# One block of cross attention and gated FFN on one core: another order of seven kinds of work in the steady loop

## Chip, core and metric

One core of a Trainium2 chip runs the whole program; nothing is shared with other cores. The metric is the device time of one execution in microseconds. Before the change three runs took 1298.39 to 1301.96 us, median 1300.64.

## What is computed

64 sequences of 128 tokens with 512 features, each with its own context of 128 tokens and 128 features:

```python
qh = layernorm(x).reshape(b, s, 4, 4, 32)            # 4 groups of 4 heads of 32
kh = vh = ctx.reshape(b, s, 4, 32)                   # 4 groups, keys = values
probs = softmax(einsum('bghsd,bgtd->bghst', qh, kh) / sqrt(32))
x = x + einsum('bghst,bgtd->bghsd', probs, vh).reshape(b, s, 512) @ Wc.T + bc
h = layernorm(x)
gate = gelu(qdot(h, w_gating[0])); ff1 = qdot(h, w_gating[1])   # fp8 inputs, 512 -> 2048
x = x + qdot(gate * ff1, w_linear)                              # fp8 inputs, 2048 -> 512
```

The attention needs float32 accuracy, the FFN's matmuls take fp8 inputs.

## The kernel before

The 64 sequences are worked on in 16 groups of four (R = 4; s is a sequence, s % 4 its place). There is no scheduler: each engine has one function in which its instructions stand in a fixed order, and semaphores (a wait for a count) connect the engines. So what is written first is issued first, and an instruction that waits holds up all that follows it on its engine.

After a fill of ten steps the steady part runs over n = 0 to 15 (a "period"). Three groups are in work at once: group n (sequences f, ...) goes through the FFN, group n + 1 (b, ...) through output projection, residual and second normalization, group n + 2 (a, ...) through first normalization, query and key turning, scores and softmax. The last two periods have less to do: n = 14 has no group a, n = 15 has only the FFN.

A period has two stages. The first is a loop over m = 0 to 15. TensorE does `up(n, m)`: four matmuls for the gate (line 676) and four for the linear half (line 684); between them it does the products of `projection(b + m // 3, m % 3)` (line 642: hi part by hi part, hi by lo, lo by hi), the transposes of queries (533), keys (548) and quantized inputs (658), and `scores_for_max` (582), a first pass of scores only to get the maxima. VectorE multiplies gate and linear half (`gated`, line 892, "product m" below), does `residual` (adds the projection to x, line 869, then statistics 873 and their aggregate 877), `quantize` (883), the maxima (`maximum`, line 842, four for each sequence), `normed` (820), and the lo parts of queries and keys. ScalarE does `gelu` (438) and the copies out of PSUM. POOL does the reciprocal roots (`rstd_first`, `rstd_second`), the sum of x and the bias bc (`bias`, line 325) and the lo part of the quotient (`attn_low`, line 317).

The second stage is a loop over i = 0 to 3: TensorE does the four `scores(a + i, g)` (605), 16 down matmuls for sequence f + i (700) in four parts, `values(a + i - 1)` (619 denominators, 623 numerators), the rest of `scores_for_max`, and `maxima_turned` (592), a transpose of the maxima, which SP copies into the queries as one more row. ScalarE does `exp` (404), `reciprocal` (410 logarithm, 412 exponential), `attn_high` (418, the hi part of the quotient) and `ffn_out` (444). VectorE does the maxima, their copy (`maxima_turned`, 851), `divide` (the quotient: 855, 857, 863), `summed` (899, the output) and `norm_first` (810, 814, statistics of the input).

Waits that the change touches:

- `values(s)` waits for `attn_done` of sequence s - 1: numerator and denominator share two banks with the sequence before, whose quotient must have been read.
- `projection(s, 0)` waits for `x1_done` of sequence s - 1, set by the residual sum: all use one bank.
- the second half of `up(m)` waits for product m - 2, and so does `gelu(m)`: two banks and two gate tiles in turn.
- `scores(a, 0)` and `scores(a, 1)` use those banks next and wait for products 14 and 15.
- `divide(s)` waits, ahead of its last step, for `alo_done` of s - 1: there is one `attn` tile.
- the reciprocal of s waits for the quotient of s - 1; `attn_high(s)` for that of s.
- `exp(s, 2)` and `exp(s, 3)` wait for `values(s - 1)`: the ring of probabilities has six places.

Of the kernel before, what the change touches and what calls it, by code (L numbers as in the profile page):

```python
# [17 lines left out]
def build(nc, x, ctx_in, Wc, bc, w_gating, w_linear, out):  # L18
# [11 lines left out]
    R = 4  # L30
# [11 lines left out]
    with es:  # L42
# [113 lines left out]
        FILL = 2 * R  # L156
# [9 lines left out]
        def quad(q):  # L166
            return 0 <= q < NQ
# [121 lines left out]
        @block.gpsimd  # L289
        def _(pool):  # L290
            nc.gpsimd.memset(ident_f[:], 0.0).then_inc(c_pool, 1)
            nc.gpsimd.memset(neg_half[:], -0.5).then_inc(c_pool, 1)
            pool.wait_ge(c_pool, 2)
            nc.gpsimd.affine_select(out=ident_f[:], in_=ident_f[:], compare_op=ALU.not_equal, fill=1.0,
                                    base=0, pattern=[[-1, P]], channel_multiplier=1).then_inc(c_pool, 1)
            for i in range(2):
                nc.gpsimd.memset(kbd[i][:].rearrange("p j g t -> p (j g t)").bitcast(F32), 0.0).then_inc(c_pool, 1)

            def rstd_first(s):
                i = s % R  # L300
                pool.wait_ge(mv1_done, s + 1)
                nc.gpsimd.tensor_scalar(ve1[:, i:i + 1], mv1[:, i, 1:2], EPS, None, ALU.add).then_inc(ve1_done, 1)
                pool.wait_ge(ve1_done, s + 1)
                nc.gpsimd.tensor_tensor(rstd1[:, i:i + 1], ve1[:, i:i + 1], neg_half[:], ALU.pow).then_inc(rstd1_done, 1)  # L304

            def rstd_second(s):
                i = s % R
                pool.wait_ge(mv2_done, s + 1)
                nc.gpsimd.tensor_scalar(ve2[:, i:i + 1], mv2[:, i, 1:2], EPS, None, ALU.add).then_inc(ve2_done, 1)  # L309
                pool.wait_ge(ve2_done, s + 1)  # L310
                nc.gpsimd.tensor_tensor(rstd2[:, i:i + 1], ve2[:, i:i + 1], neg_half[:], ALU.pow).then_inc(rstd2_done, 1)

            def attn_low(s):
                pool.wait_ge(ahi_done, s + 1)
                if s >= R:
                    pool.wait_ge(proj_done, s - R + 1)
                nc.gpsimd.tensor_tensor(attn_lo[s % R][:], attn[:], attn_hi[s % R][:].bitcast(F32),  # L317
                                        ALU.subtract).then_inc(alo_done, 1)

            def bias(s):  # L320
                if s == 0:
                    pool.wait_ge(bc_in, 16)
                x_ready(pool, s)
                pool.wait_ge(xn_done, s + 1)
                nc.gpsimd.tensor_tensor(x_of(s), x_of(s), bc_rows[:], ALU.add).then_inc(xb_done, 1)  # L325

            def load_gating(k):
                mat, c = k // KC, k % KC
                pool.dma_start(wg8[:, mat, c, :], w_gating[mat, c * P:(c + 1) * P, :]).then_inc(wg_in, 16)

            def load_linear(c):
                pool.dma_start(wl8[:, 4 * c:4 * c + 4, :],
                               w_linear[512 * c:512 * c + 512, :].rearrange("(m p) d -> p m d", p=P)).then_inc(wl_in, 16)

            rstd_first(0)
            rstd_first(1)
            for j in range(STEPS):
                if filled(j + 2):
                    rstd_first(j + 2)
                if filled(j):  # L340
                    bias(j)
                    load_gating(j)
                if filled(j - 3) and j - 3 < 6:
                    attn_low(j - 3)
                if first_quad(j - 4):
                    rstd_second(j - 4)
                if j >= FILL:
                    rstd_first(j)
                    load_linear(2 * (j - FILL))
                    load_linear(2 * (j - FILL) + 1)  # L350
            for n in PERIODS:
                a, b = (n + 2) * R, (n + 1) * R
                for m in range(MC):
                    if quad(n + 1) and m in (0, 1):
                        attn_low(b + 2 + m)
                    if quad(n + 2) and m in (3, 6):
                        rstd_first(a + 2 + m // 6)
                    if quad(n + 1) and m in (3, 6, 9, 12):
                        rstd_second(b + m // 3 - 1)
                for i in range(R):  # L360
                    if quad(n + 2):
                        if i >= 2:
                            attn_low(a + i - 2)
                        bias(a + i)
                    if quad(n + 3) and i >= 2:
                        rstd_first(a + R + i - 2)

        @block.scalar
        def _(act):
# [77 lines left out]
            for j in range(STEPS):  # L447
                if filled(j):
                    queries_hi(j)
                if filled(j + 1):  # L450
                    keys_hi(j + 1)
                if first_quad(j - 6):
                    turned(j - 6)
                if filled(j - 2):
                    exp(j - 2, 0)
                    exp(j - 2, 1)
                if filled(j):
                    keys_turned(j)
                if j == 2:
                    for c in range(J):  # L460
                        weights_hi(c)
                if filled(j - 3):
                    reciprocal(j - 3)
                if filled(j - 2):
                    exp(j - 2, 2)
                if first_quad(j - 5):
                    widen(j - 5)
                if filled(j - 3) and j - 3 < 6:
                    attn_high(j - 3)
                if filled(j - 2):  # L470
                    exp(j - 2, 3)
            reciprocal(FILL - 1)
            for n in PERIODS:
                a, b, f = (n + 2) * R, (n + 1) * R, n * R
                if n == 0 or (n > 0 and quad(n + 1)):
                    nc.scalar.preload_act_table_set(GELU)
                for m in range(MC):
                    if quad(n + 1) and m in (0, 1):
                        attn_high(b + 2 + m)
                    if quad(n + 2) and m in (2, 5, 8, 11):  # L480
                        queries_hi(a + m // 3)
                    if quad(n + 2) and m in (0, 3, 6, 9):
# [13 lines left out]
                for i in range(R):  # L496
                    if quad(n + 2):
                        exp(a + i, 0)
                        exp(a + i, 1)
                        if i >= 2:  # L500
                            attn_high(a + i - 2)
                    if quad(n) and i >= 1:
                        ffn_out(f + i - 1)
                    if quad(n + 2):
                        exp(a + i, 2)
                        if i >= 1:
                            reciprocal(a + i - 1)
                        exp(a + i, 3)
                if quad(n):
                    ffn_out(f + R - 1)  # L510
                if quad(n + 2):
                    reciprocal(a + R - 1)

        @block.tensor
        def _(pe):
# [227 lines left out]
            for n in PERIODS:  # L743
# [21 lines left out]
                for i in range(R):  # L765
                    if quad(n + 2):
                        scores(a + i, 0)
                        scores(a + i, 1)
                        if i < 3:
                            maxima_turned(a + i + 1)  # L770
                    if quad(n):
                        down(f + i, 0)
                    if quad(n + 2):
                        if i < 2:
                            scores_for_max(a + i + 2, 0)
                        scores(a + i, 2)
# [16 lines left out]
        def _(dve):  # L793
# [150 lines left out]
            for n in PERIODS:  # L944
                a, b, f = (n + 2) * R, (n + 1) * R, n * R
                for m in range(MC):
                    if m == 0 and quad(n - 1):
                        summed(f - 1)
                    if m == 1 and quad(n + 1):
                        divide(b + R - 1)  # L950
                    if quad(n) and m >= 1:
                        gated(n * MC + m - 1)
                    if quad(n + 1) and m in (3, 6, 9, 12):
                        residual(b + m // 3 - 1)
                    if quad(n + 2):
                        if m in (0, 3, 6, 9):
                            normed(a + m // 3)
# [7 lines left out]
                            maximum(a, {7: 0, 8: 1, 10: 2, 11: 3}[m])  # L965
                        if m == 13:
                            maxima_turned(a)
                        if m >= 12:
                            maximum(a + 1, m - 12)
                    if quad(n + 1) and m in (4, 7, 10, 13):  # L970
                        quantize(b + m // 3 - 1)
                if quad(n):
                    gated(n * MC + MC - 1)
                for i in range(R):
                    if quad(n + 2) and i < 3:
                        maxima_turned(a + i + 1)
# [3 lines left out]
                        summed(f + i - 1)  # L980
                    if quad(n + 2) and i < 2:
                        maximum(a + i + 2, 1)
                        maximum(a + i + 2, 2)
                    if quad(n + 3) and i >= 2:
                        norm_first(a + R + i - 2)
                    if quad(n + 2):
                        if i < 2:
                            maximum(a + i + 2, 3)
                        if i >= 1:
                            divide(a + i - 1)  # L990
            summed(NB - 1)


# [18 lines left out]
```

## Time and profile before

| | |
|---|---|
| median of three runs | 1300.64 us |
| the profiled execution, its span | 1300.2 us, 1298.6 us |
| busy: TensorE, VectorE, ScalarE, POOL | 94%, 63%, 48%, 23% of the span |
| granted TensorE clock | 0.982 of full speed |
| DMA: HBM read, written | 85.20 MB, 50.33 MB (104 GB/s) |
| chain that ended last, by engine | TensorE 42%, issue 35%, POOL 12%, VectorE 7% |

Busy shares are over the whole span, fill and tail included. A matmul's end is modelled and lies after the moment at which the next one may start, so matmuls overlap in the list; distances are best read from start to start. In the timeline a row gives the start and the length in microseconds, the engine (PE is TensorE, DVE VectorE, ACT ScalarE), the line of the kernel, the operation, what it writes and reads, and in brackets the idle time of the engine before it and what ended it.

### The profile page before, as it was taken

Reading aid. Unit: us, or ns where it says so; the run is one execution under the profiler, and the core shown is the slowest. Engines: PE = TensorE matmul, PEld = TensorE weight load, DVE = VectorE, ACT = ScalarE, POOL = GpSimd, SP = SyncE. Lnnn points to the kernel's source line nnn. Section 1 sums busy time; section 2 is a strip of 40 time slices with the busy share of each in tenths; the row PEclk is TensorE's granted clock in tenths of the full one; section 3 lists DMA queues with packets and bytes.
Section 4 is the critical chain, followed back from the end, with each engine's and each line's share of the span. In section 5 each row is a group of like instructions: output and inputs, shape, how many; then the busy total and the mean of one; then the engine's idle time right before and its main releaser. Section 6 shows DMA issues by size and latency. Waiting matters only on the chain.

```text
span 1298.6 us, 19119 instructions
## 1 busy us (share of the span) xinstructions
PE 1222.6 (94%) x6224; PEld 627.4 (48%) x6224; DVE 818.1 (63%) x1422; ACT 628.3 (48%) x1122; POOL 294.8 (23%) x405
## 2 busy tenths in 40 slices
PE   3777999999999999999999999999999999999998
PEld 1443545545454454545445454544545455454543
DVE  4574666666666766666666666667666666665532
ACT  1444455454545545354454545545454554545332
POOL 3232213131221313131131212213122231311100
PEclk9787999999999999999999999999999999999999
DMA  8875624326252442525334252433525343251000
GB/s 221 175 164 74 154 83 139 114 83 172 64 154 83 127 126 74 173 65 154 90 110 143 68 163 73 147 106 98 149 71 150 88 131 114 95 150 42 1 33 33
DMA packets 91329, 144.66 MB, mean 111 GB/s; under 512 B 12768, under 2 KB 24032, under 8 KB 91232
## 3 DMA queue, kind: packets, MB, share of 16 engines
q1 hardware_dynamic: 87968, 140.30, 36.2%
q0 software_dynamic: 3264, 3.15, 3.0%
q8 instruction: 51, 0.84, 0.3%
q14 instruction: 46, 0.38, 0.1%
HBM read 85.20 MB, written 50.33 MB: 104 GB/s over the span
## 4 chain that ended last, share of the span: by engine, by line
PE 42%; issue 35%; POOL 12%; DVE 7%; DMA 2%; SPq 1%; ACT 1%; DVEq 0%; POOLq 0%; ACTq 0%
PE bank L642 11%; PE bank L684 11%; PE bank L676 9%; POOL x_t L325 6%; POOL attn_lo L317 4%; DVE act_raw L892 2%; PE bank L700 2%; PE bank L548 2%; PE bank L582 2%; PE bank L533 2%; DVE x_t L869 1%; POOL rstd L304 1%; DMA lo_scratch<-xT_lo 1%; DMA kbd<-kT 1%; DVE negmax L842 1%
## 5 line engine op out<-in xcount | busy, mean ns | idle before, releaser
L842 DVE TENSOR_REDUCE negmax<-bank 128x4 f32<-128x512 f32 x256 | 175.4, 690 | 223.7 <-PE bank L582 223.4
L438 ACT ACTIVATE gate<-bank 128x512 bf16<-128x512 f32 x256 | 152.2, 595 | 278.9 <-PE bank L676 278.9
L684 PE MATMUL bank<-xqT,wg 128*128 128x512 bf16 x1024 | 263.0, 379 | 2.8 <-DVE act_raw L892 2.7
L676 PE MATMUL bank<-xqT,wg 128*128 128x512 bf16 x1024 | 264.1, 380 | 0.0
L700 PE MATMUL bank<-wl,act_raw 128*128 128x512 fp8e4 x1024 | 250.1, 380 | 0.0
L404 ACT ACTIVATE probs<-bank 128x512 f32<-128x512 f32 x256 | 144.8, 592 | 163.1 <-PE bank L605 102.5
L892 DVE TENSOR_TENSOR act_raw<-bank,gate 128x512 fp8e4<-128x512 f32 x256 | 175.0, 684 | 48.3 <-PE bank L684 39.8
L317 POOL TENSOR_TENSOR attn_lo<-attn,attn_hi 128x512 fp32r<-128x512 f32 x64 | 81.8, 1279 | 478.7 <-ACT attn_hi L418 478.7
L684 PEld LDWEIGHTS bank<-xqT,wg 128*128 128x128 fp8e4 x1024 | 97.7, 98 | 128.9 <-DVE act_raw L892 14.6
L582 PE MATMUL bank<-kbd,xT_hi 128*128 128x512 f32 x256 | 139.5, 545 | 18.3 <-DMA kbd<-kT 9.8
L700 PEld LDWEIGHTS bank<-wl,act_raw 128*128 128x128 fp8e4 x1024 | 89.7, 98 | 117.4 <-issue 28.0
L676 PEld LDWEIGHTS bank<-xqT,wg 128*128 128x128 fp8e4 x1024 | 88.3, 98 | 93.5 <-issue 19.3
L605 PE MATMUL bank<-qT,kT 97*128 97x512 f32 x256 | 115.2, 483 | 19.2 <-DVE act_raw L892 13.3
L309 POOL TENSOR_SCALAR ve<-mv 128x1 f32<-128x1 f32 x64 | 23.3, 364 | 364.9 <-DVE mv L877 364.9
L899 DVE TENSOR_TENSOR out_t<-x_t,y 128x512 f32<-128x512 f32 x64 | 63.4, 991 | 56.9 <-ACT y L444 56.9
L325 POOL TENSOR_TENSOR x_t<-x_t,bc_rows 128x512 f32<-128x512 f32 x64 | 93.3, 1469 | 0.0
L642 PE MATMUL bank<-wcT_hi,attn_hi 128*128 128x512 f32 x256 | 78.8, 431 | 4.6 <-DVE x_t L869 4.6
L605 PEld LDWEIGHTS bank<-qT,kT 97*128 97x128 f32 x256 | 49.7, 197 | 68.2 <-issue 56.9
L642 PE MATMUL bank<-wcT_lo,attn_hi 128*128 128x512 f32 x256 | 81.5, 440 | 0.0
L642 PE MATMUL bank<-wcT_hi,attn_lo 128*128 128x512 f32 x256 | 81.5, 440 | 0.0
L855 DVE TENSOR_TENSOR neg_rcp<-bank,rcp 128x512 f32<-128x512 f32 x64 | 44.0, 688 | 56.3 <-ACT rcp L412 56.3
L582 PEld LDWEIGHTS bank<-kbd,xT_hi 128*128 128x128 f32 x256 | 50.9, 199 | 56.0 <-DVE negmax L842 15.6
(60 smaller groups left out, 1419.0 us busy)
## 6 DMA issues: line engine op xcount, KB each, us to landing
qT<-hi_scratch SPq DMA_DIRECT2D x128, 256.0 KB, 3.7
x_t<-in_x SPq DMA_DIRECT2D x64, 256.0 KB, 2.8
hi_scratch<-xT_hi SPq DMA_DIRECT2D x64, 256.0 KB, 2.0
lo_scratch<-xT_lo SPq DMA_DIRECT2D x64, 256.0 KB, 2.2
qT<-lo_scratch SPq DMA_DIRECT2D x64, 256.0 KB, 3.3
kbd<-kT SPq DMA_DIRECT2D x256, 64.0 KB, 2.6
out<-out_t SPq DMA_DIRECT2D x64, 256.0 KB, 2.1
ctx_t<-in_ctx SPq DMA_DIRECT2D x16, 256.0 KB, 3.1
```

The lines of the kernel that those rows point to most:

```text
L317: nc.gpsimd.tensor_tensor(attn_lo[s % R][:], attn[:], attn_hi[s % R][:].bitcast(F32), ALU.subtract).then_inc(alo_done, 1)
L325: nc.gpsimd.tensor_tensor(x_of(s), x_of(s), bc_rows[:], ALU.add).then_inc(xb_done, 1)
L404: nc.scalar.activation(probs[:, t % RING, :], s_bank[t % 2][:], ACT.Exp, scale=SCALE).then_inc(exp_done, 1)
L438: nc.scalar.activation(gate[t % 2][:], g_bank[t % 2][:], ACT.Gelu_apprx_tanh).then_inc(gelu_done, 1)
L582: nc.tensor.matmul(b[:], xT_hi[i][:, g * P:(g + 1) * P], kbd[s % 2][:, :, g, :], start=True, stop=True).then_inc(mx_done, 1)
L605: nc.tensor.matmul(s_bank[t % 2][:], kT[i][0:KR + 1, g * S:(g + 1) * S], qT[i][0:KR + 1, :, g, :], start=True, stop=True).then_inc(sc_done, 1)
L642: mm = nc.tensor.matmul(proj_bank[:], u[:, j * S:(j + 1) * S], w[:, j, :], start=(term == 0 and j == 0), stop=(term == 2 and j == J - 1))
L676: mm = nc.tensor.matmul(g_bank[m % 2][:], wg8[:, 0, c, m * P:(m + 1) * P], xqT[q % 2][:, c, :], start=(c == 0), stop=(c == KC - 1))
L684: mm = nc.tensor.matmul(f_bank[m % 2][:], wg8[:, 1, c, m * P:(m + 1) * P], xqT[q % 2][:, c, :], start=(c == 0), stop=(c == KC - 1))
L700: mm = nc.tensor.matmul(d_bank[k % 2][:], act8[:, m, k * S:(k + 1) * S], wl8[:, m, :], start=(m == 0), stop=(m == MC - 1))
L842: nc.vector.tensor_reduce(negmax[s % 2][:].rearrange("p (j g) -> p g j", j=J)[:, g, :], b[:].rearrange("p (j t) -> p j t", j=J), AX.X, ALU ...
L892: nc.vector.tensor_tensor(act8[:, m, :], f_bank[m % 2][:], gate[m % 2][:], ALU.mult, saturate=False).then_inc(act_done, 1)
```

## The change

No instruction is added or taken away except one wait on POOL (for the last quantization of the period); the order is changed on four engines.

- VectorE: the residual sum goes ahead of the product in m = 3, 6, 9, 12. The fourth maximum of the second sequence (a + 1) goes behind product 15. In the second stage `divide` goes behind the second of the four maxima, ahead of the other two, and ahead of `norm_first`.
- ScalarE: in the second stage `reciprocal` goes ahead of the third exponential; `attn_high` of the third sequence (place 2) goes from the start of the next period to the end of this one, ahead of the last reciprocal (and ahead of the steady part for the fill's).
- POOL: the four bias sums leave the second stage; two stand at m = 9, two behind the first stage, after the added wait. `attn_low` of the third sequence is written at the end of the period instead of the start of the next.
- TensorE: the transpose of the fourth sequence's maxima goes behind the first four down matmuls of i = 2.

```diff
@@ POOL @@
                 if first_quad(j - 4):
                     rstd_second(j - 4)
+                if j == FILL + 1:
+                    attn_low(6)
...
                 for m in range(MC):
-                    if quad(n + 1) and m in (0, 1):
-                        attn_low(b + 2 + m)
+                    if quad(n + 1) and m == 1:
+                        attn_low(b + 3)
...
                         rstd_second(b + m // 3 - 1)
-                for i in range(R):
+                    if quad(n + 2) and m == 9:
+                        bias(a)
+                        bias(a + 1)
+                if quad(n + 2):
+                    pool.wait_ge(xq8_done, b + R)
+                    bias(a + 2)
+                    bias(a + 3)
+                for i in range(2, R):
                     if quad(n + 2):
-                        if i >= 2:
-                            attn_low(a + i - 2)
-                        bias(a + i)
-                    if quad(n + 3) and i >= 2:
+                        attn_low(a + i - 2)
+                    if quad(n + 3):
                         rstd_first(a + R + i - 2)
+                if quad(n + 2):
+                    attn_low(a + 2)
@@ ScalarE @@
+            attn_high(FILL - 2)
             reciprocal(FILL - 1)
...
-                    if quad(n + 1) and m in (0, 1):
-                        attn_high(b + 2 + m)
+                    if quad(n + 1) and m == 1:
+                        attn_high(b + 3)
...
                     if quad(n + 2):
-                        exp(a + i, 2)
                         if i >= 1:
                             reciprocal(a + i - 1)
+                        exp(a + i, 2)
                         exp(a + i, 3)
                 if quad(n):
                     ffn_out(f + R - 1)
                 if quad(n + 2):
+                    attn_high(a + R - 2)
                     reciprocal(a + R - 1)
@@ TensorE @@
                         scores(a + i, 1)
-                        if i < 3:
+                        if i < 2:
                             maxima_turned(a + i + 1)
                     if quad(n):
                         down(f + i, 0)
                     if quad(n + 2):
+                        if i == 2:
+                            maxima_turned(a + 3)
@@ VectorE @@
                         divide(b + R - 1)
+                    if quad(n + 1) and m in (3, 6, 9, 12):
+                        residual(b + m // 3 - 1)
                     if quad(n) and m >= 1:
                         gated(n * MC + m - 1)
-                    if quad(n + 1) and m in (3, 6, 9, 12):
-                        residual(b + m // 3 - 1)
...
-                        if m >= 12:
+                        if 12 <= m < 15:
                             maximum(a + 1, m - 12)
...
                     gated(n * MC + MC - 1)
+                if quad(n + 2):
+                    maximum(a + 1, 3)
...
                         maximum(a + i + 2, 1)
+                    if quad(n + 2) and i >= 1:
+                        divide(a + i - 1)
+                    if quad(n + 2) and i < 2:
                         maximum(a + i + 2, 2)
+                        maximum(a + i + 2, 3)
                     if quad(n + 3) and i >= 2:
                         norm_first(a + R + i - 2)
-                    if quad(n + 2):
-                        if i < 2:
-                            maximum(a + i + 2, 3)
-                        if i >= 1:
-                            divide(a + i - 1)
```

## Rows read from the trace of the kernel before

**Rows 1.** Windows view, one period: length; busy PE, PEld, DVE, ACT, POOL; clock; DMA.

```profile
585.17:661.57 76.40, 74.47 (x389) 38.38 (x388) 50.79 (x89) 39.17 (x70) 17.84 (x24) 1.00 0.39 115
```

**Rows 2.** Waits view: who waits for whom, total us, times, longest us.

```profile
PE bank L605 <- DVE act_raw L892: 13.3, 14, 1.0
PE bank L619 <- DVE attn L863: 5.3, 14, 0.4
PE bank L684 <- DVE act_raw L892: 2.7, 15, 0.6
DVE attn L863 <- POOL attn_lo L317: 29.9, 15, 2.0
```

**Rows 3.** Timeline, first stage of one period: m = 2, 3, 9, 12, 13.

```profile
592.99 1.03 PE L676 MATMUL bank<-xqT,wg 128*128 128x512 bf16 x4
594.17 1.04 PE L684 MATMUL bank<-xqT,wg 128*128 128x512 bf16 x4 [0.15 <-DVE act_raw L892]
596.42 1.03 PE L676 MATMUL bank<-xqT,wg 128*128 128x512 bf16 x4
597.28 1.03 PE L684 MATMUL bank<-xqT,wg 128*128 128x512 bf16 x4
598.20 1.17 PE L642 MATMUL bank<-wcT_hi,attn_hi 128*128 128x512 f32 x4
...
615.87 1.03 PE L684 MATMUL bank<-xqT,wg 128*128 128x512 bf16 x4
616.40 0.68 DVE L869 TENSOR_TENSOR x_t<-bank,x_t 128x512 f32<-128x512 f32 x1
617.23 1.17 PE L642 MATMUL bank<-wcT_hi,attn_hi 128*128 128x512 f32 x4 [0.33 <-DVE x_t L869]
617.94 0.53 DVE L820 TENSOR_SCALAR xn<-x_t,mv,rstd 128x512 f32<-128x512 f32 x1
...
628.09 0.67 DVE L842 TENSOR_REDUCE negmax<-bank 128x4 f32<-128x512 f32 x1
628.48 1.03 PE L684 MATMUL bank<-xqT,wg 128*128 128x512 bf16 x4
```

**Rows 4.** Timeline, end of the first stage and first scores of the same period.

```profile
630.50 1.38 DVE L883 TENSOR_SCALAR xq<-x_t,mv,rstd 128x512 fp8e4<-128x512 f32 x1
632.54 1.03 PE L684 MATMUL bank<-xqT,wg 128*128 128x512 bf16 x4
633.22 0.58 PE L582 MATMUL bank<-kbd,xT_hi 128*128 128x512 f32 x1
633.85 0.69 DVE L842 TENSOR_REDUCE negmax<-bank 128x4 f32<-128x512 f32 x1 [0.17 <-PE bank L582]
633.86 0.47 PE L605 MATMUL bank<-qT,kT 97*128 97x512 f32 x1
634.46 0.68 DVE L892 TENSOR_TENSOR act_raw<-bank,gate 128x512 fp8e4<-128x512 f32 x1
635.59 0.27 PE L592 MATMUL bank<-ident_f,negmax 128*16 128x128 f32 x1
```

**Rows 5.** Timeline, second stage of the same period: denominators of three sequences, one reciprocal.

```profile
642.26 0.39 PE L605 MATMUL bank<-qT,kT 97*128 97x512 f32 x1
642.58 1.07 PE L619 MATMUL bank<-probs,ones_f 128*32 128x512 f32 x8
645.74 0.63 ACT L412 ACTIVATE rcp<-rcp 128x512 f32<-128x512 f32 x1
649.35 0.58 PE L605 MATMUL bank<-qT,kT 97*128 97x512 f32 x1
650.31 1.06 PE L619 MATMUL bank<-probs,ones_f 128*32 128x512 f32 x8 [0.38 <-DVE attn L863]
656.26 0.59 PE L605 MATMUL bank<-qT,kT 97*128 97x512 f32 x1
656.77 1.06 PE L619 MATMUL bank<-probs,ones_f 128*32 128x512 f32 x8
```

## The prediction

> **What bounds the kernel now.** I read the busy lines of one steady period first: TensorE is busy 74.47 of 76.40 us at full granted clock, VectorE 50.79, ScalarE 39.17 [rows 1]. So TensorE sets the pace, and an edit pays only where it ends one of TensorE's waits. Then the waits: TensorE waits for the gated product of VectorE ahead of the scores (13.3 us), for the quotient ahead of the denominators (5.3 us) and for the product inside an up projection (2.7 us), 14 or 15 times each, so once in every full period; and VectorE itself waits 29.9 us in all, 2 us a time, in the quotient for POOL's low part [rows 2]. These waits are counted from the modelled end of the matmul before, which lies after the moment at which the next one could have started. So last I read the timeline of one period, from start to start: a group that is late is compared with the same pair of groups where nothing is waited for. The period repeats, so one stands for 14 (n = 0 to 13); the fifteenth (n = 14) has only the up projection's wait.
>
> **The change part by part.** Times below are of the period that starts at 585.17 us; a semaphore of VectorE reaches TensorE about 0.15 us after the end (residual sum 616.40 + 0.68 = 617.08, projection starts 617.23 [rows 3]).
>
> (a) Hi part of the quotient for the third sequence, ahead of the last reciprocal. The second half of `up(2)` starts 1.18 us after its first half (592.99 to 594.17), against 0.86 in `up(3)` (596.42 to 597.28) [rows 3]: 0.32 us late, waiting for product 0, which stands behind the last `divide`, which waits 2 us for the low part [rows 2], which waits for a hi part queued on ScalarE behind a reciprocal and a table load. After the change ScalarE makes that hi part before the reciprocal, while TensorE still does `up(0)`; the reciprocal's own wait (`attn_done`) is the same, so nothing new is waited for. POOL's low part is done by the time the reciprocal is, `divide` runs through, product 0 is some 2 us earlier. Behind that hi part stand the reciprocal and the first `gelu`s: it costs 0.6 us of ScalarE in a place where ScalarE idles until the denominators come. Gain 0.32, all of it: of the 2 us only 0.32 are needed. In n = 14 the same wait is the longest of its row, 0.6 us [rows 2], to be had once.
>
> (b, c) The residual sum ahead of the product in m = 3, 6, 9, 12. A projection's first term waits for the residual of the sequence before. From the start of an up projection's second half to the next matmul it takes 0.68 us when nothing is waited for (632.54 to 633.22 [rows 4]). At m = 3 it takes 0.92 (597.28 to 598.20) and at m = 9 1.36 (615.87 to 617.23) [rows 3], so 0.24 and 0.68 late. A projection's four matmuls that start late then run closer together, which gives about 0.12 of each back (worked out from the starts within the groups), so 0.12 and 0.56 net. At m = 9 the product in front of the residual takes one VectorE slot of 0.6 to 0.68 (634.46 [rows 4] is such a one); without it x1 is there at 616.6, TensorE is ready at 616.55: 0.05 remains, hidden by the same closing up. I take 0.12 and 0.55. At m = 6 and 12 nothing is late today. The price is the product, which now stands behind residual, statistics and their aggregate: 616.40 to 617.94, 1.54 us [rows 3]. Sum and order of the pair are unchanged for what follows, so the product ends where the pair ended: about 618.0 at m = 9, and 628.2 at m = 12, where the next maximum starts at 628.09; it is needed by the second half of `up(13)` at 628.48 [rows 3]. With 0.15 us of latency 0.13 us is left at m = 12, the narrowest of the four. I cost it at nothing; without that cover it is what the rival below prices. At m = 3 and 6 the residual also waits for a projection that ends during the up projection, and the products behind it are needed two up projections later.
>
> (d) Product 15 ahead of the last maximum of the second sequence. Today VectorE does the maximum (633.85) and then product 15 (634.46 + 0.68 = 635.14); the second scores wait for the product and the transpose of the maxima follows at 635.59 [rows 4]. 1.73 us after the first scores (633.86); of that 13.3 / 14 = 0.95 is the wait [rows 2]. After: the product can start when the second half of `up(15)` is through. That half ends at 632.54 + 1.03 = 633.57 [rows 4], so the product runs from about 633.6 to 634.3; VectorE is free by then if the quantization no longer takes 1.38 us (630.50 [rows 4]), which the new place of the bias sums ensures. The maximum follows and ends at 634.9, so the transpose is released at 635.02 instead of 635.59. The wait changes its owner: TensorE now waits for the maximum. Gain 0.57. Both ends: 0.95 if the maximum is early, 0 if product and maximum slip as a pair.
>
> (e, f) Quotient ahead of the second, third and fourth maximum's work and of the input statistics; reciprocal ahead of the third exponential; the transpose of the fourth sequence's maxima behind the first four down matmuls. The denominators of the second sequence start 0.96 us after the scores (649.35 to 650.31), of the third 0.51 (656.26 to 656.77), against 0.32 where nothing is waited for (642.26 to 642.58) [rows 5]: 0.64 and 0.19 late, both for `attn_done`. Even with today's reciprocal (645.74 + 0.63 = 646.37 [rows 5]) three instructions of 0.7 end at 648.5, over a microsecond before 649.67, when TensorE would be ready. With the reciprocal ahead of an exponential that has to wait for the whole of `values` anyway it is sooner by another microsecond. Gain 0.61 (0.03 of it closes up) and 0.19. What is late next: the two maxima behind the quotient: with its end at about 647.6, two slots of 0.65 and the latency they are there at 649.0. The transpose that needs them used to stand right behind the scores and would stall; moved behind four down matmuls it comes at about 649.4, so 0.4 is left. Its copy on VectorE today comes after the quotient, and then no later, so SP issues the row of maxima no later and the scores' wait for it does not become the last. The third exponential is later by 0.3 to 0.6 us and is needed two down groups later; input statistics are needed in the next period.
>
> (g) Bias sums, on POOL. Two move to m = 9, behind `rstd_second(b+2)`, two behind an added wait for the last quantization. Queued behind that wait on POOL are these two sums and then `attn_low(a)`, wanted some 15 us later; the sums' readers are residuals of the next period. At m = 9 the next POOL work that somebody waits for, `rstd_second(b+3)`, comes three up projections later. So nothing on the path; the use is the shorter quantization, counted in (d), and free POOL beside the later sums of the outputs. SP's queue keeps its order; it gets its triggers earlier or unchanged.
>
> The quantization that runs beside two bias sums takes 1.38 us [rows 4]. The Trainium skill (SBUF — State Buffer, "Who interferes with whom") says that VectorE and GpSimd share a port pair, which a VectorE instruction with two SBUF inputs or in a 2-port mode and a GpSimd one take in turns, the later one blocked to the end. By that rule the change frees the quantization, yet sets POOL's sums and low parts beside other such instructions (the keys' low part, the quotient's second step); no row shows these two meeting, so it gets a rival below.
>
> Sum per full period: 0.32 + 0.12 + 0.55 + 0.57 + 0.61 + 0.19 = 2.36 us; 14 of them 33.0 us, and 0.6 once in n = 14: 33.6 us. The profiled execution took 1300.2 us (span 1298.6 and 1.6 around it): 1266.6. The median of the runs, 1300.64, is 0.4 above it, which is noise here. I say 1266.
>
> **The rivals.**
> 1. Part of it is taken back: (d) gives nothing, since product and maximum slip as a pair, and (e) is eaten by the transpose that waits for the maxima behind the quotient. For it: margins of 0.4 us and less; against: the rows leave VectorE idle around them. 1266.6 + 14 × (0.57 + 0.61) = 1283.
> 2. A blocked port comes onto the path once a period, at product 0 or 1, where POOL's low part and the keys' low part now meet. Price at most one such instruction's 1.38 us [rows 4]: 14 × 1.38 = 19, so 1286. Against: the products there have over 1.5 us to spare.
> 3. The change does not do what it says: the waits are the shadow of another chain (ScalarE's table loads, the maxima's DMA) that comes to the same end, and TensorE waits for that instead. 1300, give or take 4. Against: VectorE has 25 us idle in each period and ScalarE 37 [rows 1].
> 4. Slower: the residual chain of 1.54 us [rows 3] ahead of the product makes the product the last arrival. It decides from the point where the product comes later than the second half of the next up projection but one; at m = 12 0.13 us is missing for that. If all four places in a period pay the whole chain: 4 × 1.54 × 14 = 86, so 1353; m = 12 alone, 21, would leave it faster (1288).
>
> **How the numbers follow.** My forecast 0.64, rival 1 0.20, rival 2 0.06, rival 3 0.04, rival 4 0.06. Faster by over 0.3% (the least that a measurement here can tell): the first three, 0.90. Within it: rival 3, 0.04. Slower: rival 4, 0.06. The likeliest case's own range is 1258 (all of (d), 0.95 instead of 0.57, so 5 less, and what closes up in (b) and (c)) to 1273 (half of (d) and a late product at m = 12 of 0.2). To leave out no more than 2 in 10 it must reach to rival 1 as well: 1258 to 1285.
>
> **What would show it.** Right: the steady period falls from 76.40 to about 74.0; the waits of the scores for the product, of the denominators for the quotient and of the projection for the residual go; a wait of the transpose (line of `maxima_turned`) for the maximum appears, about 0.3 us each; the quotient no longer waits for the low part; the quantization takes half the time. Wrong: a new TensorE wait for the product inside up projections 4, 7, 10 or 13 (rival 4), or for the maximum above half a microsecond a time (rival 1), VectorE instructions of 1.38 us ahead of the first two products (rival 2), or an unchanged period.

## The result, and the profile after

The changed kernel took 1267.6 to 1273.5 us, median 1269.37 of four runs, against 1300.34 for the kernel before, also of four: a ratio of 0.9765, 95% interval 0.9748 to 0.9783. The forecast was 1266. The profiled execution's span fell from 1298.6 to 1267.7 us, by 30.9; 33.6 had been forecast.

The windows view of one steady period of the changed kernel, with the columns of [rows 1]:

```profile
571.62:645.95 74.33, 74.04 (x389) 38.49 (x388) 50.46 (x89) 39.08 (x70) 17.20 (x24) 1.00 0.40 118
```

The period is 2.07 us shorter than in [rows 1], and of TensorE's 76.40 - 74.47 = 1.93 us of idle time 0.29 are left. VectorE and ScalarE do the same work in less time, at the same clock of TensorE. Fourteen such periods give 29.1 us, n = 14 another 0.74 (start to start of its first up matmul and the next period's: 56.51 before, 55.77 now). The last 1.0 us lies in the fill, whose length differs by more than that between kernels with the same code there (last section), so it can't be put down to the change.

In the waits view none of the four rows of [rows 2] is left: neither TensorE's three nor VectorE's wait for the low part; nor does the projection (653) wait for the residual. This is what TensorE waits for in their place (the first row is its weight load, which stands ahead of the matmul):

```profile
PEld bank L603 <- DVE negmax L855: 9.3, 18, 1.3
PE bank L603 <- DVE negmax L855: 2.1, 4, 0.8
```

Line 603 is the transpose of the maxima, line 855 the maximum: product 15's wait has changed its owner, as forecast. Four of the 18 lie in the fill (the second row's four are those) and were there before the change; new are the 14 in the steady part, 0.35 us each.

The timeline of the first stage, to be laid beside [rows 3] (687 and 695 are the two halves of an up projection, 653 the projection, 905 product 11):

```profile
653.77 1.03 PE L687 MATMUL bank<-xqT,wg 128*128 128x512 bf16 x4
654.63 1.03 PE L695 MATMUL bank<-xqT,wg 128*128 128x512 bf16 x4
...
657.74 1.03 PE L695 MATMUL bank<-xqT,wg 128*128 128x512 bf16 x4
658.41 1.28 PE L653 MATMUL bank<-wcT_hi,attn_hi 128*128 128x512 f32 x4
...
676.20 1.03 PE L695 MATMUL bank<-xqT,wg 128*128 128x512 bf16 x4
676.96 1.20 PE L653 MATMUL bank<-wcT_hi,attn_hi 128*128 128x512 f32 x4
...
687.26 0.67 DVE L905 TENSOR_TENSOR act_raw<-bank,gate 128x512 fp8e4<-128x512 f32 x1
688.25 1.03 PE L695 MATMUL bank<-xqT,wg 128*128 128x512 bf16 x4
```

The half of `up(2)` follows after 0.86 us (1.18 before), the projection at m = 3 after 0.67 (0.92), at m = 9 after 0.76 (1.36). Product 11 ends at 687.93, 0.32 before the half that needs it.

The end of the first stage, beside [rows 4] (616 scores, 603 transpose, 711 down):

```profile
617.98 1.03 PE L695 MATMUL bank<-xqT,wg 128*128 128x512 bf16 x4
619.04 0.69 DVE L905 TENSOR_TENSOR act_raw<-bank,gate 128x512 fp8e4<-128x512 f32 x1 [0.45 <-PE bank L695]
619.28 1.06 PE L616 MATMUL bank<-qT,kT 97*128 97x512 f32 x2
619.65 0.68 DVE L855 TENSOR_REDUCE negmax<-bank 128x4 f32<-128x512 f32 x1
620.39 0.28 PE L603 MATMUL bank<-ident_f,negmax 128*16 128x128 f32 x1
```

From the first scores to the transpose it takes 1.11 us, 1.73 before: 0.62 gained, 0.57 forecast. VectorE now idles 0.45 us ahead of product 15, which starts as soon as its up half is through.

The second stage, beside [rows 5] (711 down, 630 denominators, 413 exponentials, 876 the last step of the quotient):

```profile
632.43 1.28 DVE L855 TENSOR_REDUCE negmax<-bank 128x4 f32<-128x512 f32 x2
633.38 1.04 PE L711 MATMUL bank<-wl,act_raw 128*128 128x512 fp8e4 x4
634.26 0.27 PE L603 MATMUL bank<-ident_f,negmax 128*16 128x128 f32 x1
634.28 0.48 PE L616 MATMUL bank<-qT,kT 97*128 97x512 f32 x1
634.70 1.06 PE L630 MATMUL bank<-probs,ones_f 128*32 128x512 f32 x8
...
637.00 1.07 ACT L413 ACTIVATE probs<-bank 128x512 f32<-128x512 f32 x2
638.57 0.69 DVE L876 SCALAR_TENSOR_TENSOR attn<-bank,neg_rcp 128x512 f32<-128x512 f32 x1
...
639.97 1.04 PE L711 MATMUL bank<-wl,act_raw 128*128 128x512 fp8e4 x4
640.65 0.58 PE L616 MATMUL bank<-qT,kT 97*128 97x512 f32 x1
641.16 1.07 PE L630 MATMUL bank<-probs,ones_f 128*32 128x512 f32 x8
```

The second sequence's denominators start 0.42 us after the scores (0.96 before). The third's start 0.51 after them, exactly as before: what the prediction took for a late start of 0.19 us is still there. It is no wait: the two things that these denominators wait for, the third sequence's last exponential and the second's quotient, ended at 638.07 and 639.26, at least 1.9 us before they start at 641.16.

### The profile page after: what moved, and what is told of

Same layout as the page of the kernel before. It is cut to its first block, busy times and chain, and to the rows that moved or that the text cites. A ratio compares the mean times of both kernels' runs of the same rounds, so it can differ in the third digit from the quotient of the medians.

```text
span 1267.7 us, 19119 instructions
## 1 busy us (share of the span) xinstructions
PE 1214.0 (96%) x6224; PEld 627.9 (50%) x6224; DVE 813.0 (64%) x1422; ACT 627.1 (49%) x1122; POOL 285.8 (23%) x405
## 4 chain that ended last, share of the span: by engine, by line
PE 92%; DMA 3%; DVE 2%; issue 1%; SPq 1%; ACT 1%; ACTq 0%; DVEq 0%
PE bank L711 18%; PE bank L687 18%; PE bank L695 17%; PE bank L653 14%; PE bank L616 5%; PE bank L593 5%; PE bank L630 5%; PE bank L634 4%; PE bank L544 2%; DMA kbd<-kT 2%; PE bank L559 2%; PE bank L669 1%; PE bank L603 1%; SPq L212 1%; DVE negmax L855 1%
## 5 line engine op out<-in xcount | busy, mean ns | idle before, releaser
L413 ACT ACTIVATE probs<-bank 128x512 f32<-128x512 f32 x256 | 138.8, 591 | 122.0 <-PE bank L616 122.0
L325 POOL TENSOR_TENSOR x_t<-x_t,bc_rows 128x512 f32<-128x512 f32 x64 | 81.2, 1288 | 36.0 <-DVE xq L896 36.0
L309 POOL TENSOR_SCALAR ve<-mv 128x1 f32<-128x1 f32 x64 | 14.3, 223 | 324.9 <-DVE mv L890 324.9
L389 ACT ACTIVATE xT_hi<-bank 128x512 fp32r<-128x512 f32 x64 | 38.2, 597 | 86.3 <-PE bank L544 86.3
```

Of the source, the lines that this page charges most:

```text
L413: nc.scalar.activation(probs[:, t % RING, :], s_bank[t % 2][:], ACT.Exp, scale=SCALE).then_inc(exp_done, 1)
```

## The experiments

The fill moves the total by a few microseconds either way, so beside each median stands the steady period: the start of the table load ahead of the period's first `gelu`, n = 6 to n = 7, in the one profile of each kernel. Kernel before: 589.40 to 665.80, 76.40; changed kernel: 575.85 to 650.18, 74.33. Each ratio is to runs of the kernel before made beside it (medians 1299.63 to 1301.71 us), so kernels are better compared by ratio or period than by median.

| kernel | median, us | ratio to before, 95% | period, us |
|---|---|---|---|
| the changed kernel | 1269.37 | 0.9765 (0.9748 to 0.9783) | 74.33 |
| before + hi part | 1291.50 | 0.9937 (0.9918 to 0.9955) | 75.95 |
| before + residual sum first | 1288.62 | 0.9908 (0.9892 to 0.9924) | 75.68 |
| before + product 15 first | 1290.23 | 0.9922 (0.9904 to 0.9939) | 75.80 |
| before + quotient, reciprocal, transpose | 1292.69 | 0.9939 (0.9925 to 0.9953) | 76.00 |
| changed, bias sums back | 1269.34 | 0.9774 (0.9753 to 0.9796) | 74.33 |
| changed, transpose back | 1275.74 | 0.9815 (0.9793 to 0.9837) | 74.71 |
| changed, third `values` early | 1269.87 | 0.9773 (0.9753 to 0.9794) | 74.23 |
| changed, product 11 later | 1275.16 | 0.9813 (0.9795 to 0.9830) | 74.66 |
| changed, keys first | 1266.84 | 0.9734 (0.9719 to 0.9749) | 74.07 |
| changed, keys first, transpose behind down | 1267.86 | 0.9734 (0.9716 to 0.9752) | 74.08 |

**One part alone: the third hi part.**

```diff
+            attn_high(FILL - 2)
             reciprocal(FILL - 1)
...
-                    if quad(n + 1) and m in (0, 1):
-                        attn_high(b + 2 + m)
+                    if quad(n + 1) and m == 1:
+                        attn_high(b + 3)
...
                 if quad(n + 2):
+                    attn_high(a + R - 2)
                     reciprocal(a + R - 1)
```

> The kernel before with ScalarE's part for the third hi part alone (made ahead of the last reciprocal). Theory 'each wait for itself': product 0 is no longer late, the second half of up(2) follows its first after 0.86 us instead of 1.18, in n = 14 after 0.87 instead of 1.62: 14 x 0.32 + 0.75 = 5.2 us off, about 1295. Rival 'only together': with the other waits in place product 0 only waits somewhere else, 1300 unchanged.

The first theory, each wait for itself, holds: faster by 0.63%, and the period 0.45 shorter, 0.13 more than expected. The 0.13 is the projection at m = 3. Its timeline in this kernel (686 the up half, 644 the projection):

```profile
591.64 1.03 PE L686 MATMUL bank<-xqT,wg 128*128 128x512 bf16 x4
592.32 1.28 PE L644 MATMUL bank<-wcT_hi,attn_hi 128*128 128x512 f32 x4
```

0.68 us, no wait: with VectorE no longer held up in the quotient, the residual sum (590.54 to 591.23) is in time although it still stands behind its product.

**One part alone: the residual sum.**

```diff
+                    if quad(n + 1) and m in (3, 6, 9, 12):
+                        residual(b + m // 3 - 1)
                     if quad(n) and m >= 1:
                         gated(n * MC + m - 1)
-                    if quad(n + 1) and m in (3, 6, 9, 12):
-                        residual(b + m // 3 - 1)
```

> The kernel before with the residual sum ahead of the product alone. Theory 'each wait for itself': at m = 3 the projection starts 0.67 us after the up half instead of 0.92, at m = 9 0.7 to 0.8 instead of 1.36, net 0.13 + 0.56 = 0.69 a period, 9.7 us off, about 1291. Rival 'the products pay': product 2 stands behind the residual while VectorE is still late from the division, so the second halves of up(4) and up(13) wait, each up to 0.5 us: 0 to 10 us worse than that, up to 1300.

0.72 us off the period, near the first theory's 0.69; no product pays, although VectorE is still late from the quotient here (the only up halves that wait for a product are those of `up(2)`, as before). Faster by 0.92%, the largest single part.

**One part alone: product 15.**

```diff
-                        if m >= 12:
+                        if 12 <= m < 15:
                             maximum(a + 1, m - 12)
...
                     gated(n * MC + MC - 1)
+                if quad(n + 2):
+                    maximum(a + 1, 3)
```

> The kernel before with product 15 ahead of the last maximum alone; the bias sums stay, so the last quantization keeps its 1.38 us. Theory 'the shorter quantization is needed' (the prediction's): VectorE is late at product 15, the gain is nearly nothing or some 0.2 us a period, 3 us or less, 1297 or more. Rival 'VectorE catches up': product 15 waits for its up half anyway and starts at once, the whole 0.62 us a period that the changed kernel shows, 8.7 us, about 1291.5.

The rival theory holds: 0.60 us off the period, nearly the whole 0.62. The timeline (883 quantization, 892 products 14 and 15, 684 the half of `up(15)`, 592 the transpose):

```profile
625.35 1.39 DVE L883 TENSOR_SCALAR xq<-x_t,mv,rstd 128x512 fp8e4<-128x512 f32 x1
627.39 1.03 PE L684 MATMUL bank<-xqT,wg 128*128 128x512 bf16 x4
627.85 1.30 DVE L892 TENSOR_TENSOR act_raw<-bank,gate 128x512 fp8e4<-128x512 f32 x2
629.81 0.28 PE L592 MATMUL bank<-ident_f,negmax 128*16 128x128 f32 x1
```

The quantization takes its 1.39 us, products 14 and 15 then run one behind the other and end at 629.15, when product 15 alone could have ended at 629.14 (its up half is through at 627.39 + 1.03 = 628.42, the start 0.03 later and the length 0.69 as in the changed kernel). So the prediction's condition, a shorter quantization, was not needed.

**One part alone: quotient, reciprocal and the transpose of the fourth maxima.** The hunks of the diff in the second stage without `attn_high`, shortened:

```diff
-                        exp(a + i, 2)
                         if i >= 1:
                             reciprocal(a + i - 1)
+                        exp(a + i, 2)
...
+                    if quad(n + 2) and i >= 1:
+                        divide(a + i - 1)
...
+                        if i == 2:
+                            maxima_turned(a + 3)
```

> The kernel before with reciprocal, quotient and the transpose of the fourth maxima moved in the second stage, and nothing else. The prediction's reading: denominators of the second sequence 0.61 and of the third 0.19 us earlier, 0.80 a period, 11.2 us, 1289. Theory from the trace of the changed kernel: the second gains 0.43 and the third nothing, since its 0.51 us from the scores to the denominators is no wait: 6.0 us, 1294.

0.40 us off the period, half of the prediction's 0.80. The scores (605) and denominators (619) of the second and third sequence in this kernel:

```profile
646.12 0.48 PE L605 MATMUL bank<-qT,kT 97*128 97x512 f32 x1
646.53 1.06 PE L619 MATMUL bank<-probs,ones_f 128*32 128x512 f32 x8
...
652.49 0.58 PE L605 MATMUL bank<-qT,kT 97*128 97x512 f32 x1
653.00 1.06 PE L619 MATMUL bank<-probs,ones_f 128*32 128x512 f32 x8
```

The second sequence gains, the third keeps its 0.51 although its quotient now comes far sooner.

**The bias sums back in the second stage.**

```diff
-                    if quad(n + 2) and m == 9:
-                        bias(a)
-                        bias(a + 1)
-                if quad(n + 2):
-                    pool.wait_ge(xq8_done, b + R)
-                    bias(a + 2)
-                    bias(a + 3)
...
+                        bias(a + i)
```

> The changed kernel with the four bias sums back in POOL's second stage and without POOL's added wait. Theory 'bias sums are only cover': the quantization takes 1.38 us again but product 15 is in time, low parts still come before the quotient: 1269, within 0.3%. Rival 'their move is needed': quantization, products 13 to 15 and the outputs' sums are late by 0.7 us and TensorE waits for it, 0.3 to 0.7 us a period: 1273 to 1279.

The same to the hundredth of a microsecond in the period. The seventh edit is worth nothing here.

**The transpose back in front of the down matmuls.**

```diff
-                        if i < 2:
+                        if i < 3:
                             maxima_turned(a + i + 1)
...
-                        if i == 2:
-                            maxima_turned(a + 3)
```

> The changed kernel with the transpose of the fourth maxima back right behind the second scores (i = 2). Theory 'its cover is needed': the last maximum ends at about 0.35 us after TensorE is ready for the transpose, plus 0.15 latency, so TensorE waits some 0.45 us a period: 6 us slower than the changed kernel, 1275. Rival 'the maxima are early enough': 1269, unchanged.

0.38 us longer a period, 5.3 us in 14, and 6.4 in the medians: the cover is needed. The two maxima behind the quotient end at 639.13, and the transpose follows (853 maxima, 616 scores, 603 transpose):

```profile
637.85 1.28 DVE L853 TENSOR_REDUCE negmax<-bank 128x4 f32<-128x512 f32 x2
638.14 0.81 PE L616 MATMUL bank<-qT,kT 97*128 97x512 f32 x2
639.18 0.28 PE L603 MATMUL bank<-ident_f,negmax 128*16 128x128 f32 x1 [0.23 <-DVE negmax L853]
```

Without the move this part would have given back 0.38 of the 0.40 that it brings alone.

**The third sequence's denominators in front of the down matmuls.**

```diff
+                        if i == 3:
+                            values(a + 2)
                     if quad(n):
                         down(f + i, 0)
...
-                        if i >= 1:
+                        if i in (1, 2):
                             values(a + i - 1)
```

> The changed kernel with the third sequence's denominators and numerators (i = 3) right behind the first two scores, ahead of four down matmuls and the third scores. Theory 'the 0.51 us is no wait': a score that follows a down matmul is recorded 0.19 us before it can really run, so a denominator group that follows the second score starts 0.32 to 0.42 us after it and the period stays 74.33 us, 1269. Rival 'a wait of 0.19 for the exponentials': with the wait gone 0.19 us a period or 2.7 us faster, 1266.6; if the exponentials are the last arrival, placed earlier it waits longer and is slower by some microseconds.

The times are the same (1269.87 and 1269.37); the period is 0.10 shorter, between the two theories. The timeline (616 scores, 630 denominators, 711 down):

```profile
641.22 0.82 PE L616 MATMUL bank<-qT,kT 97*128 97x512 f32 x2
641.96 1.07 PE L630 MATMUL bank<-probs,ones_f 128*32 128x512 f32 x8
...
643.82 1.04 PE L711 MATMUL bank<-wl,act_raw 128*128 128x512 fp8e4 x4
644.50 0.81 PE L616 MATMUL bank<-qT,kT 97*128 97x512 f32 x2
645.15 2.76 PE L711 MATMUL bank<-wl,act_raw 128*128 128x512 fp8e4 x12
```

Two scores that follow each other are 0.42 apart (worked out within the row), so the denominators follow the second one after 0.32. The score behind four down matmuls is recorded 0.68 after the first of them, as in the changed kernel (639.97 to 640.65), where four down matmuls need 0.86 (0.216 each by the row of twelve: 2.76 us less the last one's 0.38, over 11 distances): it is written down 0.19 us early, wherever it stands. That is the 0.19 of the third sequence. The 0.10 lies elsewhere, in one change fewer between scores and down matmuls (from the fourth scores to the down group 0.33 us when denominators and numerators stand in front of them, 643.02 to 643.35 in the changed kernel; 0.23 here, 645.15 less the second score's 644.92). The period alone does not decide between the theories; that no wait was there is shown by the rows of the changed kernel, where exponential and quotient end long before, and by the part alone above, where the quotient came sooner and the 0.51 stayed.

**Product 11 one instruction later.**

```diff
+                    if quad(n + 2) and m == 12:
+                        maximum(a + 1, 0)
                     if quad(n) and m >= 1:
                         gated(n * MC + m - 1)
...
-                        if 12 <= m < 15:
+                        if 13 <= m < 15:
                             maximum(a + 1, m - 12)
```

> The changed kernel with product 11 one VectorE instruction later (behind the first maximum of the second sequence at m = 12). Theory 'the margin of 0.17 us is real': the product comes 0.6 us later, the second half of up(13) waits 0.43 us a period: 6 us slower than the changed kernel, 1275. Rival 'the up half has more room than the rows show': 1269, unchanged; rival 4's price would then be nowhere near.

0.33 us longer a period (0.43 expected) and 5.8 us in the medians; the half of `up(13)` now waits:

```profile
690.82 1.04 PE L695 MATMUL bank<-xqT,wg 128*128 128x512 bf16 x4 [0.17 <-DVE act_raw L905]
```

So the margin that the prediction read at m = 12 is real, and rival 4's mechanism exists; it was only not reached.

**A version that is faster still: the keys' copy ahead of `gelu`.** In all traces above the transposes of quantized inputs at m = 12 start 0.28 us later than at m = 15, behind ScalarE's copy of the fourth keys.

```diff
+                    if quad(n + 2) and m in (3, 6, 9, 12):
+                        keys_turned(a + m // 3 - 1)
                     if quad(n):
                         gelu(n * MC + m)
-                    if quad(n + 2) and m in (3, 6, 9, 12):
-                        keys_turned(a + m // 3 - 1)
```

> The changed kernel with ScalarE's copy of the turned keys ahead of gelu in m = 3, 6, 9, 12. Theory: the transposes of the quantized inputs at m = 12 wait 0.28 us a period for the copy of the fourth keys, which stands behind a gelu that waits for its up half; ahead of it it is in time: 14 x 0.28 = 3.9 us faster than the changed kernel, 1265.5. Rival: the copy delays the gelu of m = 12 by 0.1 or more and product 12 with it: no gain, 1269.

The period falls by 0.26 to 74.07 (0.28 expected), and the median is 1266.84. Its interval against the kernel before still touches that of the changed kernel (0.9749 and 0.9748), so the times alone do not tell the two apart; the period says that it is faster, by 14 x 0.26 = 3.6 us.

**And the second sequence's transpose behind the down matmuls.** The edit is `if i in (0, 2)` in place of `if i == 2` at the moved transpose, and `if i == 1` in place of `if i < 2` at the one in front.

> The same as the kernel with the keys first, and the transpose of the second sequence's maxima behind the first four down matmuls of i = 0. Theory: TensorE's wait for the last maximum (0.27 us a period between the second scores and this transpose) is covered by the down matmuls: 14 x 0.2 to 0.27 = 2.8 to 3.8 us faster than that kernel, 1262. Rival: the later copy of the maxima now ends last for the second pass of the third sequence's scores, which waits for it: no gain or up to 2 us slower.

Nothing: 74.08. From the first scores to the second down group of this kernel it takes 3.01 us (619.64 to 622.65), as many as without the edit (3.00). The rival's wait is there:

```profile
619.64 1.06 PE L616 MATMUL bank<-qT,kT 97*128 97x512 f32 x2
622.06 0.19 PEld L593 LDWEIGHTS bank<-kbd,xT_hi 128*128 128x128 f32 x1 [0.29 <-DVE negmaxT L864]
622.65 1.04 PE L711 MATMUL bank<-wl,act_raw 128*128 128x512 fp8e4 x4
```

The second pass of the third sequence's scores (593) waits for the copy of the maxima (864), which now comes later.

## Why the prediction was right, and where it missed

- What bounds the kernel: right. Each of the four groups of edits shortens the period when it stands alone: 0.45, 0.72, 0.60 and 0.40, in sum 2.17 for 2.07 together. The 0.1 in between is the projection at m = 3, whose wait either the hi part or the residual's new place ends.
- (a): 0.32 forecast, 0.32 found at the up half (alone, the m = 3 projection came with it); in n = 14 0.74 for 0.6.
- (b, c): 0.67 forecast, 0.72 alone; no product paid. The bound of 0.13 us at m = 12 was real (0.17 measured: 688.25 less 687.93 and 0.15).
- (d): 0.57 forecast, 0.62 found, 0.60 alone; the new owner of the wait as forecast. The step in it that failed is the condition "if the quantization no longer takes 1.38 us, which the new place of the bias sums ensures": VectorE makes up for the long quantization, and with the bias sums back the period is the same. The size was right, this reason for it was not.
- (e, f): the term that was mis-sized, 0.80 forecast, 0.40 alone. The prediction compared 649.35 to 650.31 and 656.26 to 656.77 with 642.26 to 642.58 [rows 5]. In the first two pairs the scores follow down matmuls and are recorded 0.19 us early; in the reference pair they follow a pass for the maxima. Held against its own kind, 0.51, the second sequence was late by 0.96 - 0.51 = 0.45, and the third not at all. The step that failed is "both for `attn_done`": in the kernel before, the quotients (863) that the second and the third sequence's denominators wait for were

```profile
649.47 0.69 DVE L863 SCALAR_TENSOR_TENSOR attn<-bank,neg_rcp 128x512 f32<-128x512 f32 x1
...
655.58 0.69 DVE L863 SCALAR_TENSOR_TENSOR attn<-bank,neg_rcp 128x512 f32<-128x512 f32 x1
```

The first ends 0.15 us before the denominators start (650.16 to 650.31), the second 0.50 us before (656.27 to 656.77). Two more rows said so: this wait is counted 14 times [rows 2], once a period and not twice, and the two scores recorded early are also the longer ones, 0.58 and 0.59 us against 0.39 [rows 5]. Together (e, f) gave 0.43 (2.07 less 0.32, 0.72 and 0.60 above) instead of 0.80: 0.37 a period, 5.2 us in 14. Less the 1.1 us that (a) to (d) gave more than forecast, 0.1 in n = 14 and the 1.0 us of the fill that leaves some 3 us, about the 2.7 by which the span missed. The 1.0 us of the fill was luck: without it the forecast would have been further off.
- (g): right that it costs nothing; its use, counted in (d), was none.
- Rival 1 did not happen: the transpose of the fourth maxima has no wait (634.26, right behind its down group; the maxima end at 633.71), and (d) gained in full. The experiment shows that it would have happened for the quotient without the transpose's move. Rival 3 did not happen: each wait that went shortened the period, and in the changed kernel's chain that ended last TensorE has 92%, after 42% before. Rival 4 came within 0.17 us.
- Rival 2, the shared port: the meetings take place, and cost nothing on the path, as no wait of TensorE for a product is left. The keys' low part (845) beside POOL's low part (317) and beside bias sums (325), in the changed kernel:

```profile
653.08 0.28 DVE L845 TENSOR_TENSOR ks<-ctx_t,ks 128x128 f32<-128x128 f32 x1
653.09 1.41 POOL L317 TENSOR_TENSOR attn_lo<-attn,attn_hi 128x512 fp32r<-128x512 f32 x1 [3.94 <-ACT attn_hi L427]
...
678.69 2.55 POOL L325 TENSOR_TENSOR x_t<-x_t,bc_rows 128x512 f32<-128x512 f32 x2
679.32 0.79 DVE L845 TENSOR_TENSOR ks<-ctx_t,ks 128x128 f32<-128x128 f32 x1
```

In the first meeting VectorE is 0.01 us ahead, keeps its 0.28 and POOL takes 1.41 (1.28 at 641.61, beside an output sum that came later). In the second POOL is ahead, and the keys' low part ends at 680.11, 0.15 us after the first of the two sums (679.96, worked out within the row). This agrees with the Trainium skill (SBUF — State Buffer, "Who interferes with whom"), by which the one that comes second is blocked until the first is through. The hold-up measured here is shorter than a block to the end: POOL lost 0.13 us to an instruction of 0.28, and the keys' low part needed only 0.15 us behind the sum.

## What to carry to other kernels

When a wait is sized from start to start, the reference pair must have the same kind of instruction in front of it, not only the same pair of instructions: a recorded start can be early, here by 0.19 us, depending on what runs before. Then look whether what is waited for really ended last. On an engine with a written order, look for the instruction that only stands in front of the one that somebody waits for, and check by hand what its own reader has to spare; moving a producer often needs a second move (here the transpose) that covers what is now late. Where the fill is noisy, compare steady periods in the traces: within a trace, nearly all agree to a few hundredths of a microsecond.

## What the runs showed that was not expected

The fill's length varies: the first table load of the steady part came between 128.40 and 132.98 us in the twelve profiles, although most of these kernels have the same fill. Within a trace the fourteen steady periods agree to 0.07 us, but for one period in four of the traces that is 0.09 to 0.23 us longer. TensorE's longest wait in the fill, up to 10 us in one piece, is for the copies that spread the keys. Its granted clock, 1.00 in the steady part, was 0.83 to 0.91 of full speed over the first 130 us (0.83 in the kernel before and 0.91 in the changed one), and 0.83 in four of the five longest fills. Which of these makes a fill long is not shown. Two single runs can differ by some 4 us for the fill alone, about as much as one of these edits is worth.
